# A hybrid layer on eight cores: inner weights loaded behind the second group of rows, four tiles normalised on VectorE

### Which function is being tuned?

```python
x = x + _L0_attn_a_ref(_layernorm(x, axis=-1), ...)   # state-space block: rms norm, projection, convolution, scan
x = x + _L0_ffn_ref(_layernorm(x, axis=-1), ...)      # 8 experts, the best 2 of each row
x = x + _L0_attn_b_ref(_layernorm(x, axis=-1), ...)   # attention over the 4 sequences
x = x + _L0_ffn_ref(_layernorm(x, axis=-1), ...)

# in _L0_attn_a_ref
h = _rms(hidden, g_in)
proj = h @ W_in.T
x = proj[..., o1:o2]
xt = jnp.transpose(x, (0, 2, 1))
xc = jax.lax.conv_general_dilated(xt, conv_w, (1,), [(D_CONV - 1, 0)], feature_group_count=D_INNER, ...)
x = jax.nn.silu(jnp.transpose(xc + conv_b[None, :, None], (0, 2, 1)))
```

### What was edited?

The transfer of the inner weights `wx` (128 KB) is issued by SyncE, third on its queue behind the two first groups of `x`, and no longer by ScalarE between `cols` and `win_dt`. VectorE normalises all four tiles of the second group; before, GpSimd did tiles 6 and 7.

```diff
@@ block.sync
             for g in range(2):
                 sp.dma_start(x[:, 4 * g:4 * g + 4, :], x_win[:, 4 * g:4 * g + 4, :]).then_inc(x_in[g], 16)
+            sp.dma_start(wx[:, :, :], wx_d).then_inc(wx_in, 16)
             sp.wait_ge(x_in[1], 16)
             sp.wait_ge(wx_in, 2 * 16)
@@ block.gpsimd
             power(lr[:, 0:4], lv[:, 0:4], 4, (ln_var, ln_rstd), 1)
             power(lr[:, 4:8], lv[:, 4:8], 4, (ln_var, ln_rstd), 2)
-            pool.wait_ge(ln_rstd, 2)
-            for i in (6, 7):
-                ins = pool.tensor_scalar(h[:, i, :], x[:, i, :], mv[:, i, 0:1], lr[:, i:i + 1], ALU.subtract, ALU.mult)
-            ins.then_inc(h_pool, 1)
             pool.wait_ge(h0_lo, 1)
@@ block.scalar
             act.dma_start(cols[:, :], cols_d).then_inc(col_in, 16)
-            act.dma_start(wx[:, :, :], wx_d).then_inc(wx_in, 16)
             act.dma_start(win_dt[:, :], wdt_d).then_inc(wx_in, 16)
@@ block.vector
             normalize(0)
-            normalize(1, 2)
+            normalize(1)
@@ block.tensor, turn(g)
                 pe.wait_ge(h_ready, (1, 2, 3, 4)[g])
-                if g == 1:
-                    pe.wait_ge(h_pool, 1)
```

More of the change, by code:

```diff
@@ L249, in hybrid_layer @@
             "diag_act diag_pool wxu_hi wxu_made wtap_made wtap_hi wtap_lo brow_made wm_psum wm_made wc_psum wc_hi wc_made wBC_hi wBC_made gu_hi gu_made db2_made gub_made")
-        h_pool = sem("h_pool")
         ln_var, ln_rstd, ln_shift, h_ready, hT_psum, hT_hi, hT_ready, own_var, own_rstd, res_coef, res_ready = sems(
```

### What did one profiled run look like?

The page is one execution under the profiler, slowest core; times in us unless marked ns, Lnnn a source line. Parts: engine busy times, 40 slices in busy tenths (PEclk is TensorE's granted clock), DMA queues, the critical chain, the costliest instruction groups (busy, mean ns, idle before and its releaser), DMA issues.

```text
span 112.5 us, 2293 instructions; the slowest of 8 cores (110.7 to 112.5 us)
## 1 busy us (share of the span) xinstructions
PE 103.3 (92%) x848; PEld 92.5 (82%) x848; DVE 77.4 (69%) x229; ACT 54.9 (49%) x122; POOL 42.9 (38%) x78
## 2 busy tenths in 40 slices
PE   3999699999998999999998799999999979999991
PEld 3988589999997688878976598987689877889890
DVE  0059597746897999959177698977464747598871
ACT  0344418376899979313439267750262110395500
POOL 6337865689739330096824301020313004002200
PEclk9999967999999999999999999999999999999999
DMA  1815779940000000000000000000000000000001
GB/s 45 132 69 125 129 199 318 277 178 6 3 9 0 0 0 0 6 0 0 0 6 0 0 0 6 0 0 3 0 0 0 6 0 0 0 0 0 6 0 47
DMA packets 2365, 4.41 MB, mean 39 GB/s; under 512 B 537, under 2 KB 1329, under 8 KB 2226
## 3 DMA queue, kind: packets, MB, share of 16 engines
q1 hardware_dynamic: 1904, 4.03, 14.0%
q10 hardware_dynamic: 450, 0.23, 0.9%
HBM read 4.13 MB, written 0.13 MB: 38 GB/s over the span
## 4 chain that ended last, share of the span: by engine, by line
PE 57%; DVE 20%; ACT 7%; DMA 5%; POOL 4%; issue 4%; DVEq 0%
PE convA L1207 7%; PE convB L1207 6%; DMA x<-in_x 5%; PE stateEven L1311 4%; PE turnA L1207 3%; PE stateOdd L1573 3%; PE small L1238 3%; PE convC L1207 3%; POOL lr L374 3%; PE stateOdd L1311 2%; PE convC L1479 2%; PE turnB L1207 2%; DVE xs L1073 2%; DVE bst L1010 2%; DVE xc L1085 2%
## 5 line engine op out<-in xcount | busy, mean ns | idle before, releaser
L374 POOL TENSOR_TENSOR lr<-lv,minus_half 128x1 f32<-128x1 f32 (+1 forms) x10 | 7.5, 754 | 17.8 <-DVE lv L1012 15.2
L1319 PE MATMUL stateEven<-WxT 128*128 128x256 f32 x64 | 10.1, 295 | 0.0
L508 POOL TENSOR_SCALAR xc<-xc 128x512 f32<-128x512 f32 x4 | 2.5, 616 | 19.0 <-ACT xc L720 19.0
L1319 PE MATMUL stateEven<-ident 128*128 128x128 f32 x38 | 8.0, 383 | 1.7 <-POOL ident L369 1.7
L1319 PEld LDWEIGHTS stateEven<-ident 128*128 128x128 f32 x38 | 7.2, 288 | 1.8 <-POOL ident L369 1.7
L1319 PEld LDWEIGHTS stateEven<-WxT 128*128 128x128 f32 x64 | 8.5, 193 | 0.1
L791 DVE BATCH_NORM_STATS2 bst<-x 128x6 f32<-128x128 f32 x16 | 3.5, 278 | 6.9 <-DMA x<-in_x 6.9
L1085 DVE SCALAR_TENSOR_TENSOR xc<-xc,xs 128x512 f32<-128x512 f32 (+1 forms) x10 | 6.0, 619 | 0.8
L1573 PE MATMUL stateOdd<-wdn,xc 128*128 128x128 f32 x32 | 5.3, 294 | 0.2 <-DVE xc L1085 0.2
L485 POOL TENSOR_TENSOR M<-M,Sb 128x512 f32<-128x512 f32 x2 | 2.5, 1266 | 7.3 <-DVE M L953 7.3
L1311 PE MATMUL stateEven<-xs,h 128*128 128x256 f32 (+1 forms) x16 | 4.9, 398 | 0.2 <-DVE xs L931 0.2
(11 more groups left out here) (342 smaller groups left out, 298.6 us busy)
## 6 DMA issues: line engine op xcount, KB each, us to landing
x<-in_x SPq DMA_DIRECT2D x4, 256.0 KB, 5.4
gu_raw<-in_gu SPq DMA_DIRECT2D x1, 1024.0 KB, 12.6
wzbc<-in_wzbc SPq DMA_DIRECT2D x1, 640.0 KB, 10.0
wdn<-in_dn SPq DMA_DIRECT2D x1, 512.0 KB
attw<-in_att SPq DMA_DIRECT2D x1, 256.0 KB
y<-in_wx ACTq DMA_DIRECT2D x1, 128.0 KB
y<-in_wxt SPq DMA_DIRECT2D x1, 128.0 KB
conv_bias<-in_bias SPq DMA_DIRECT2D x1, 128.0 KB
```

The lines of the kernel that those rows point to most:

```text
L374: pool.tensor_tensor(dst, src, minus_half[:, 0:n], ALU.pow).then_inc(done[1], 1)
L1319: pe.matmul(pZ[0][:, 0:rows.shape[1]], weights, rows, start=True, stop=True)
```

### How fast was the old version?

| what | us |
|---|---|
| median of 3 runs | 113.91 (113.36 to 114.03) |
| profiled execution, its own time | 114.23 |
| its span on the slowest core, core 0 | 112.5 |
| spans of cores 1 and 2, mean granted clock 1.000 | 110.7, 110.8 |
| spans of the other cores, mean granted clock 0.985 | 111.9 to 112.5 |
| TensorE busy, core 0 | 103.3 (92%) |
| VectorE busy, core 0 | 77.4 (69%) |
| ScalarE busy, core 0 | 54.9 (49%) |
| GpSimd busy, core 0 | 42.9 (38%) |

### What did the forecast say?

The prediction took the kernel to be bound by its start up to about 24 us. It summed 0.4 us (normalisation) and 0.3 us (transfer) to a 0.7 us gain, forecasting 113.2 us, range 112.0 to 114.6.

### Faster or slower?

Faster: a run takes 1.4% less time than it did.

| | before | after |
|---|---|---|
| median, us | 113.85 (12 executions, 113.36 to 114.43) | 112.48 (12 executions, 111.84 to 122.55) |
| ratio, with 95% interval | | 0.9858 (0.9831 to 0.9885) |
| profiled execution, its own time | 114.23 | 112.32 |
| its span on the slowest core | 112.5 (core 0) | 110.6 (core 4) |
| TensorE busy on that core | 103.3 | 102.5 |

The kernel became 1.4% faster. In some executions, with the old kernel and with the new, two to four cores of one half of the chip run at a mean granted clock of 0.80 to 0.92 and the time is 120 us or more; the ratios leave these out, and with them every execution over 1.5% above the fastest of its kernel, while the averages over executions further down leave out only the former.

The account below looks back on a forecast made before the run.

Parts of the forecast that it names:

- The bound: Up to about 24 us the start bounds the kernel; TensorE then runs nearly without a gap, so gains are mostly kept.
- The normalisation, 0.4 us: Second group's tiles 6 and 7 on VectorE, 0.32 us each: the second turn starts 0.4 us earlier than waiting for GpSimd.
- VectorE's next work moves back: VectorE's taps and halves move back 0.64 us, ending at about 13.5, before ScalarE's copy ends at about 13.85.
- The weights' transfer, 0.3 us: At the start, 128 KB of weights no longer compete with x, whose first group may land 0.3 us earlier.
- The clock: the term put at nothing: Convolution at half clock, 15 to 17 us: shifted TensorE idle time could bring or spare about 1.5 us; not summed.
- The other side: Weights land after 9.5 us, TensorE and ScalarE wait a microsecond, more cores at half clock: 115.2 us; slower by over 1%: 0.16.

### Why was the prediction right in direction and wrong in size?

The main cause of the outcome is the normalisation of two tiles on VectorE instead of GpSimd: alone it gave a ratio of 0.9853 (0.9820 to 0.9886), where the whole change gave 0.9858 (0.9831 to 0.9885) and the weights' transfer alone 1.0002 (0.9971 to 1.0032). It works in two ways: the first product starts 0.7 us earlier, and TensorE keeps its full clock there more often. For the whole change both are of about the same size on the slowest core. The ratio of the normalisation alone rests on the faster half of its executions; over all of them the slowest core fell from 112.20 us to 111.39 with it (16 executions) and to 110.75 with both parts (15).

What failed is the sum of 0.4 us for the normalisation and 0.3 for the transfer. The first term measured 0.7, the second, made alone, gave the slowest core nothing (112.15 us against 112.20), and a third, the clock, was put at nothing and measured about 0.7.

**The bound: right.** The prediction held the kernel to be bound by its start, with TensorE nearly without a gap from the first product on, so that what the start gives is kept. On cores at full clock the time fell by 0.74 us, from 110.61 to 109.87 on average, for a stretch that became 0.68 us shorter.

**The normalisation, 0.4 us: right mechanism, too small.** It was worked out that two more tiles on VectorE at 0.32 us each would let the second turn start 0.4 us earlier. The 0.32 was 1.91 us divided by six tiles, and that span held a wait between the fourth and the fifth tile: on the slowest core the first group's turn was released at about 10.9 us and the power for the second group only at 11.03. Tiles that follow each other take 0.28 us, four of them 1.12. And the handovers at GpSimd took 0.10 us ahead of its tiles and 0.14 behind them, where those of VectorE took 0.03 and 0.04. In the chain of waits, 1.89 us between power and turn became 1.20. With this, the term is 0.7. That VectorE's next work moves back but still ends before ScalarE's copy releases the last operand was right: after the change VectorE still waits 0.48 us there.

One tile took 0.83 us on GpSimd in the profile before and 0.34 on VectorE, 2.4 times less, and back to back 0.28. The Trainium skill ("GPSIMD Engine Reference", section 4.1, Engine selection) puts elementwise work on VectorE, and calls operations with one input roughly line-rate on GpSimd. The trace bears out the first. For this operation, a tile of 128 x 128 with two scalars per row, the 0.83 us do not bear out the second. It is this form that is slow there: in the same profile GpSimd clipped 128 x 512 with two constants, four times the elements, in 0.62 us.

**The weights' transfer, 0.3 us: the failed estimate.** It was assumed that `x` lands 0.3 us earlier once 128 KB no longer compete with it, and that this reaches the end. With the transfer moved alone the kernel took 113.94 us against 113.9. Cores at full clock gained 0.27 us (110.34 against 110.61), so the estimate comes near for a core that keeps its clock, as long as the normalisation is not in. But the time is that of the slowest of eight, mostly one that had lost its clock: 112.15 against 112.20. Nor is the earlier landing steady. The second group's statistics started at 6.75 to 8.30 us in one profile of the changed kernel and at 7.34 to 8.40 in another, against 8.02 to 8.41 before. Over all cores of four profiles with the transfer moved they started at 7.77 us on average, and at 7.94 over four without, while the averages of single profiles differ by up to 0.4 us within each four. Whether the transfer is worth something on top of the normalisation stays open: the slowest core averaged 110.75 us with both parts (15 executions) and 111.39 with the normalisation alone (16), a difference of 0.64 with a standard error of 0.35, while the cores at full clock are level on average, 109.87 and 109.83.

**The clock: the term put at nothing.** The prediction named the half clock from 15 to 17 us and 1.5 us that could be brought or spared, and then gave it no sign and no place in the sum. The sign was in its own first term: a turn that starts earlier takes idle time from TensorE just ahead of that stretch. Between 11 and 13 us TensorE was idle for 0.99 us before and 0.28 after, and the share of cores' executions below a mean clock of 0.99 fell from 36% to 2.5%. The slowest core gained 1.45 us, of which 0.74 is the earlier start; the other 0.7 is what is left, and is put down to the clock. Two runs show that the idle time acts, apart from the start, and set the size between 0.5 and 1.0 us. With about 0.9 us of unused matmuls put into the old kernel's gap, the first product started as before and the slowest core took 111.71 us instead of 112.20, with 11% of cores low, and in its profile both low cores lost their clock only behind 60 us. With the filler ahead of the first product taken out of the changed kernel, the first product started as early as before, 48% of cores were low and the slowest core took 111.71 us instead of 110.75.

The Trainium skill ("TensorE: Matmul & The Clock Gate", section "What's actually happening") says that the clock follows how busy TensorE has lately been, seen through a window that runs free of the kernel's start. The trace agrees: in the profile before, eight cores with the same program and the same gap of 0.98 to 0.99 us split into five whose clock fell to half between 13 and 15 us and three whose clock did not fall there, and the share of low cores moved with the idle time.

**The other side.** The way to a slower kernel, weights that land after 9.5 us, did not come: the product of weights and taps started at 7.93 to 8.43 us on all cores, no later than the 8.23 to 8.56 before, and at 7.49 to 8.71 in a second profile of the changed kernel. On some cores TensorE did wait for them, up to 1.3 us; on each of these the second turn still waited for VectorE's tiles afterwards, so nothing was lost by it.

The predicted 113.2 us, in a range of 112.0 to 114.6, stands against 112.48 measured. The direction was right and the time lay in the range, but the forecast gain of 0.7 us was half of the 1.4 measured. The outcome, faster by over 1%, had been given a chance of 0.34. That 0.7 is also what cores at full clock gained (0.74) is luck: it was added from 0.4 and 0.3, and came from 0.7 and nothing.

### What carries over to other kernels?

Take a duration that is to be added from a run of instructions without a wait inside it, and count the handover on both sides of an engine that is taken out of a chain. Where a profile shows a half clock on some cores, ask of every change how much TensorE idle time it takes away or adds just ahead of that place: with 36% of the cores' executions low, 39 of 41 executions of the kernel before had at least one such core, so that a loss of one core in three counts almost in full, and even work that nobody reads can pay (ratio 0.9950, 0.9908 to 0.9992). An earlier landing that differs from core to core is worth what it gives to the slowest core, not what it gives on average.

### What did the runs show of the hardware that was not expected?

A single microsecond of idle time on TensorE brought the half clock on about every second core: with 0.95 us of idle time opened ahead of the convolution, 38 of 80 cores' executions were low; with it filled, 3 of 120. The half clock costs its core 1.3 to 1.5 us: the first 24 matmuls take 4.56 us instead of 3.1, and in the kernel before low cores took 111.85 us against 110.56 at full clock (30 executions).

There is a second place. In the changed kernel's profile core 4 ran at half clock for a while around 61 to 66 us, with its first product at 13.37 us and a span of 110.6, while core 6 with its first product at 13.76 us and the full clock took 109.8. Here is core 4's window (its us, TensorE busy and matmuls, clock, DMA share, GB/s), and TensorE's two waits ahead of the fall:

```profile
44.00:64.00 20.00, 18.64 (x187) 0.94 0.00 1
```

```profile
56.68 0.33 PE L1197 MATMUL stateEven<-ident,y 128*128 128x128 f32 x1 [0.72 <-ACT yT L674]
...
60.04 0.33 PE L1197 MATMUL small<-ident,xn 128*128 128x128 f32 x1 [0.53 <-DVE xn L1041]
```

So there too a microsecond or so of idle time, in two pieces, stands ahead of the loss. Core 6, which kept its clock, has the same two waits of 0.72 and 0.53 us. No run filled them, and the cause of this loss is not shown.
